# One column block of layer 3 computed inside the attention layer's row loop, with TensorE's work and the queues reordered

## The edit

In the row loop, the first six chunks (of eight) of layer 3's column block 0 are loaded one per group into a free 1 MB buffer (`early`), and TensorE multiplies them in groups 2 to 7, four products a group (`early_product`). The last two chunks are done behind the loop and at the end of the next block's stream. Streaming starts with block 1. The attention product has one accumulator bank (`acc2`) where it had two in turn. On TensorE the four quarters of a tile's turns are split in two halves, with other work placed between or behind them. On ScalarE the first `penalty` moves ahead of the last two kernel passes of layer 1, and one `copy_turned` moves from the third tile of a group to behind the `weights` of the fourth. On GpSimd the fills for layer 3 move ahead of the last block's statistics. VectorE's body for block 0 is written out ahead of its loop, with another count to wait for.

```diff
--- before.py
+++ after.py
@@ -47,6 +47,7 @@
 TURN_LAG = 5
 WIDE = 6
 AHEAD = 2
+EARLY_ROW = 11
 UNITS = ([(c, i) for c in range(NC - 1) for i in range(WIDE)] + [(c, WIDE) for c in range(NC - 1)]
          + [(NC - 1, i) for i in range(WIDE + 1)] + [(c, WIDE + 1) for c in range(NC)])
 NU = len(UNITS)
@@ -143,6 +144,8 @@
 
         PT = [Q[:, 4096 * (u + 1):4096 * (u + 2)].rearrange("p (t i) -> p t i", t=NT // 2) for u in range(3)]
 
+        early = Q[:, 2048:4096]
+
         def turned_part(pair, part):
             return PT[(2 * pair + part) % 3]
 
@@ -173,10 +176,10 @@
         def bank(i, n=1):
             return ps[:, 512 * i:512 * (i + n)]
 
-        def acc(b, off=0, w=BW):
-
-            return ps[:, bass.ds((b % 2) * BW + off, w)]
-
+        def acc(b):
+            return ps[:, bass.ds(((b + 1) % 2) * BW, BW)]
+
+        acc2 = bank(0)
         epi, epi2 = bank(2), bank(7)
         epi_k = epi.rearrange("p (k d) -> p k d", d=P)
         turn = [bank(3, 2).rearrange("p (t i) -> p t i", i=P), bank(5, 2).rearrange("p (t i) -> p t i", i=P)]
@@ -224,6 +227,7 @@
         stream_in = [sem(f"stream_in{u}") for u in range(STREAMS)]
         raw_in = [sem(f"raw_in{u}") for u in range(RAWS)]
         consts = sem("consts")
+        early_in = sem("early_in")
         dconst = sem("dconst")
         chunk_in = [sem(f"chunk_in{c}") for c in range(NC)]
         row_in = [sem(f"row_in{s}") for s in range(RS)]
@@ -335,6 +339,12 @@
             def load_row(r):
                 sp.dma_start(row_of(r), adj_v[:, r, :]).then_inc(row_in[r % RS], 16)
 
+            def load_early(c):
+                if c:
+                    sp.wait_ge(used[3], c)
+                sp.dma_start(early.rearrange("p (t i) -> p t i", t=CT),
+                             adjT_v[:, CT * c:CT * (c + 1), 0:BW]).then_inc(early_in, 16)
+
             for r in range(NT):
                 if r < 2:
                     stream_slot_free(NB * NC - 4 + 2 * r)
@@ -347,11 +357,16 @@
                 else:
                     sp.wait_ge(p_turned, 4 * (r - RS + 1))
                 load_row(r)
+                if r >= EARLY_ROW and (r - EARLY_ROW) % BT == 0:
+                    load_early((r - EARLY_ROW) // BT)
 
             for c in range(NC):
                 sp.wait_ge(p_turned, 4 * (NT - RS + c // 2 + 1))
-                load_chunk(0, c)
-            with sp.Fori(1, NB) as b:
+                load_chunk(1, c)
+                if c == 5:
+                    load_early(NC - 2)
+            load_early(NC - 1)
+            with sp.Fori(2, NB) as b:
                 for c in range(NC):
                     sp.wait_ge(used[3], b * NC + (c + 1 - NC))
                     load_chunk(b, c)
@@ -436,7 +451,7 @@
 
             def stream(b, L, G, src, wait_chunk, hooks, wait_table=None):
 
-                if not isinstance(b, int):
+                if not isinstance(b, int) or b >= 2:
                     pe.wait_ge(acc_copied[L], b - 1)
                 for c in range(NC):
                     wait_chunk(b, c)
@@ -452,7 +467,7 @@
 
             def landed(layers):
 
-                return lambda b, c: pe.wait_ge(chunk_in[c], b * 16 + 16 * (layers * NB + 1))
+                return lambda b, c: pe.wait_ge(chunk_in[c], b * 16 + 16 * layers * NB)
 
             def slot(c, k):
                 return A[:, c, k * BW:(k + 1) * BW]
@@ -541,9 +556,9 @@
                 if k - TURN_LAG in LAST_OF[0:WIDE + 1]:
                     turn_result1(LAST_OF.index(k - TURN_LAG))
 
-            def turn_weights(r):
+            def turn_weights(r, half):
                 pe.wait_ge(p_ok, r + 1)
-                for q in range(4):
+                for q in (2 * half, 2 * half + 1):
                     if 4 * r + q >= 2:
                         pe.wait_ge(pt_ok, r * 4 + (q - 1))
                     for t in range(8):
@@ -556,7 +571,7 @@
                 pe.wait_ge(pt_ok, g * (4 * BT) + (8 * h + 4 + 2 * (part + 1)))
                 src = turned_part(2 * g + h, part)
                 for j in range(NT // 2 * part, NT // 2 * (part + 1)):
-                    mm = nc.tensor.matmul(acc(g, h * 256, 256), Ga[:, j, :], src[:, j - NT // 2 * part, :],
+                    mm = nc.tensor.matmul(acc2[:, h * 256:(h + 1) * 256], Ga[:, j, :], src[:, j - NT // 2 * part, :],
                                           start=j == 0, stop=j == NT - 1)
                 mm.then_inc(m_done, 1)
 
@@ -570,27 +585,48 @@
                     pe.wait_ge(g4_st, b)
                 next_table(2, b, [(epi, W31[:, :]), (epi2, W32[:, :])])
 
+            def early_product(c, k):
+                if k == 0:
+                    pe.wait_ge(early_in, 16 * (c + 1))
+                    pe.wait_ge(g_ok[2], c + 1)
+                mm = nc.tensor.matmul(acc(0), Gb[:, CT * c + k, :], early[:, k * BW:(k + 1) * BW],
+                                      start=c == 0 and k == 0, stop=c == NC - 1 and k == CT - 1)
+                if k == CT - 1:
+                    mm.then_inc(used[3], 1)
+
+            def beside_weights(g, k):
+                if g >= 2:
+                    early_product(g - 2, k)
+
             for g in range(NB):
-                turn_weights(g * BT)
+                turn_weights(g * BT, 0)
                 if g == 0:
                     turn_result1(NB - 1)
                 else:
                     half_block(g - 1, 1, 1)
-                turn_weights(g * BT + 1)
+                turn_weights(g * BT, 1)
+                beside_weights(g, 0)
+                turn_weights(g * BT + 1, 0)
+                if g:
+                    t1_attention(g - 1)
+                beside_weights(g, 1)
+                turn_weights(g * BT + 1, 1)
                 if g == 0:
                     pe.wait_ge(h_rows[1], NB)
                 else:
-                    t1_attention(g - 1)
-                if g > 1:
-                    pe.wait_ge(acc_copied[2], g - 1)
+                    pe.wait_ge(acc_copied[2], g)
                 half_block(g, 0, 0)
-                turn_weights(g * BT + 2)
+                turn_weights(g * BT + 2, 0)
                 half_block(g, 0, 1)
+                turn_weights(g * BT + 2, 1)
                 if g:
                     turn_rows(2, g - 1)
-                turn_weights(g * BT + 3)
+                beside_weights(g, 2)
+                turn_weights(g * BT + 3, 0)
+                beside_weights(g, 3)
                 if g:
                     last_tables(g - 1)
+                turn_weights(g * BT + 3, 1)
                 half_block(g, 1, 0)
             half_block(NB - 1, 1, 1)
 
@@ -612,12 +648,23 @@
                 mm.then_inc(sq_mm, 1)
 
 
-            stream(0, 3, Gb, slot, landed(0),
+            def early_end():
+                pe.wait_ge(g4_st, NB)
+                pe.wait_ge(l3_const, 4)
+                spread_d(0)
+                for k in range(CT):
+                    early_product(NC - 1, k)
+
+            for k in range(CT):
+                early_product(NC - 2, k)
+            pe.wait_ge(acc_copied[2], NB)
+            stream(1, 3, Gb, slot, landed(0),
                    {0: lambda: t1_attention(NB - 1), 3: lambda: turn_rows(2, NB - 1),
-                    5: lambda: last_tables(NB - 1)}, wait_table=lambda c: pe.wait_ge(g_ok[2], c + 1))
-            pe.wait_ge(g4_st, NB)
-            pe.wait_ge(l3_const, 4)
-            with pe.Fori(1, NB) as b:
+                    5: lambda: last_tables(NB - 1), 6: early_end},
+                   wait_table=lambda c: pe.wait_ge(g_ok[2], c + 1))
+            stream(2, 3, Gb, slot, landed(0),
+                   {2: lambda: squares(0), 4: lambda: spread_d(1), 7: lambda: squares(1)})
+            with pe.Fori(3, NB) as b:
                 stream(b, 3, Gb, slot, landed(0),
                        {1: lambda: spread_d(b - 1), 4: lambda: squares(b - 1)})
             spread_d(NB - 1)
@@ -773,6 +820,17 @@
                     act.wait_ge(y_rows[1], i)
                 nc.scalar.activation(yT[:, :], acc1(i), ACT.Copy).then_inc(acc_copied[1], 1)
 
+            def penalty(r):
+                act.wait_ge(row_in[r % RS], 16 * (r // RS + 1))
+                if r >= 2:
+                    act.wait_ge(mx_ok, r - 1)
+                elif r == 1:
+                    act.wait_ge(used[1], LAST_OF_PART0 + 1)
+                else:
+                    act.wait_ge(g_ok[0], NB)
+                    act.wait_ge(deg_mm, NB)
+                nc.scalar.activation(pen[r % 2], row_of(r), ACT.Exp, scale=-STEEP, bias=lnbig_c).then_inc(pen_ok, 1)
+
             act.wait_ge(dconst, 8)
             for k in range(NU):
                 for b in range(NB):
@@ -783,22 +841,13 @@
                     if k == TURNED_AT[b]:
                         copy_turned(0, b)
                 inverse(k)
+                if k == NU - 1:
+                    penalty(0)
                 if k:
                     kernel(k - 1)
                 if k - TURN_LAG - 1 in LAST_OF[0:WIDE + 1]:
                     copy_result1(LAST_OF.index(k - TURN_LAG - 1))
```

(37 more changed lines are left out.)

## The computation

```python
h = jnp.maximum(_layernorm(x), 0.0)
x = x + _L0_gnn_ref(h, adj, W, b)                 # relu([h, adj @ h] @ W.T + b)
h = jnp.maximum(_layernorm(x), 0.0)
x = x + _L1_gnn_ref(h, adj, W, B, mu, sigma)      # exp kernel of adj, times (h @ W + B)
h = jnp.maximum(_layernorm(x), 0.0)
# layer 2
logits = adj * (f1[:, None] + f2[None, :])
bias_mat = -1e9 * (1.0 - (adj > 0))
x = x + softmax(leaky_relu(logits, 0.01) + bias_mat, axis=1) @ h
h = jnp.maximum(_layernorm(x), 0.0)
# layer 3
z = leaky_relu(d[:, None] * (adj @ (d[:, None] * h)) @ W1 + b1, 0.1)
S = top4_of_each_row(exp(-distance(z, z) / 2))
x = x + lap_mul(S + adj, h) @ W2 + b2
```

## Baseline

| what | value |
| --- | --- |
| time, median of 3 | 1815.67 us (1815.29 to 1816.45) |
| profiled execution | 1816.8 us, span 1815.1 us |
| PE / DVE / ACT / POOL busy, share of the span | 91% / 72% / 56% / 17% |
| row loop, 815 to 870 us (55 us): PE / DVE / ACT busy | 46.8 / 54.1 / 46.5 us, granted clock 0.93 |
| layer 3, 1145 to 1200 us (55 us): PE / DVE / ACT busy | 55.0 / 12.6 / 3.5 us, granted clock 1.00, DMA share 0.87 |
| TensorE, 580 to 590 us | idle |

### Profiler output for the unedited kernel

The page is one execution under the profiler, slowest core; times in us unless marked ns, Lnnn a source line. Parts: engine busy times, 40 slices in busy tenths (PEclk is TensorE's granted clock), DMA queues, the critical chain, the costliest instruction groups (busy, mean ns, idle before and its releaser), DMA issues.

```text
span 1815.1 us, 16498 instructions
## 1 busy us (share of the span) xinstructions
PE 1660.2 (91%) x5715; PEld 949.6 (52%) x5732; DVE 1308.6 (72%) x1255; ACT 1015.2 (56%) x819; POOL 316.3 (17%) x241
## 2 busy tenths in 40 slices
PE   5979999999895688789888899999999999999998
PEld 3634444444342577778777764444444444444443
DVE  4798887788878999999999802212299999953331
ACT  2598888887999888788887720000144445500000
POOL 1000000000214101212022103000001010157770
PEclk9989999999998699999899999999999999999999
DMA  9788888887563253334344459888700000099994
GB/s 325 238 290 311 279 284 277 278 291 281 173 206 115 93 186 145 145 140 168 138 163 149 149 191 315 273 285 271 252 0 0 12 0 12 12 309 366 359 363 140
DMA packets 158573, 362.10 MB, mean 199 GB/s; under 512 B 8482, under 2 KB 17570, under 8 KB 154290
## 3 DMA queue, kind: packets, MB, share of 16 engines
q1 hardware_dynamic: 112466, 276.86, 44.0%
q10 hardware_dynamic: 40176, 69.74, 11.7%
q0 software_dynamic: 5872, 14.75, 2.4%
HBM read 355.01 MB, written 6.31 MB: 199 GB/s over the span
## 4 chain that ended last, share of the span: by engine, by line
PE 61%; DVE 16%; issue 11%; ACT 10%; DMA 1%; POOL 1%; SPq 0%; DVEq 0%; ACTq 0%; POOLq 0%
PE ps L446 23%; PE ps L420 11%; PE ps L433 10%; DVE work L1205 6%; PE ps L626 4%; ACT adj_ring L805 4%; PE ps L551 3%; PE ps L559 3%; DVE adj_ring L1133 2%; DVE adj_ring L1130 2%; ACT work_small L801 2%; ACT work L815 1%; DVE work L1209 1%; DVE work L1074 1%; ACT work L801 1%
## 5 line engine op out<-in xcount | busy, mean ns | idle before, releaser
L626 PE MATMUL ps<-work 128*128 128x512 f32 x512 | 261.6, 592 | 1.8 <-issue 0.7
L551 PE MATMUL ps<-ident,adj_ring 128*128 128x128 f32 x1024 | 151.1, 311 | 89.8 <-ACT adj_ring L805 53.5
L420 PE MATMUL ps<-adj_ring,table_a 128*128 128x512 f32 x512 | 230.0, 595 | 1.6 <-DVE table_a L1005 1.6
L559 PE MATMUL ps<-work,table_a 128*128 128x256 f32 x1024 | 227.9, 381 | 2.6 <-ACT table_a L723 2.6
L446 PE MATMUL ps<-adj_ring,table_b 128*128 128x512 f32 x512 | 223.5, 593 | 1.6 <-POOL work L1328 1.6
L446 PE MATMUL ps<-adj_ring,table_a 128*128 128x512 f32 x512 | 221.3, 592 | 0.8 <-ACT table_a L901 0.7
L559 PEld LDWEIGHTS ps<-work,table_a 128*128 128x128 f32 x1024 | 193.3, 191 | 28.4 <-ACT table_a L723 3.0
L433 PE MATMUL ps<-work,table_b 128*128 128x512 f32 x432 | 197.6, 604 | 11.0 <-ACT work L765 11.0
L551 PEld LDWEIGHTS ps<-ident,adj_ring 128*128 128x128 f32 x1024 | 136.1, 161 | 105.1 <-ACT adj_ring L805 56.7
L1298 POOL TENSOR_TENSOR small<-small,columns 128x4 f32<-128x4 f32 x16 | 57.8, 3615 | 638.1 <-DVE small L1025 638.1
L446 PEld LDWEIGHTS ps<-adj_ring,table_a 128*128 128x128 f32 x512 | 96.7, 190 | 120.0 <-issue 120.0
(11 more groups left out here) (169 smaller groups left out, 2145.6 us busy)
## 6 DMA issues: line engine op xcount, KB each, us to landing
adj_ring<-in_adjT SPq DMA_DIRECT2D x192, 1024.0 KB, 6.7
adj_ring<-in_adjT ACTq DMA_DIRECT2D x64, 1024.0 KB, 5.5
adj_ring<-in_adj SPq DMA_DIRECT2D x32, 2048.0 KB, 7.7
work<-in_inlT SPq DMA_DIRECT2D x8, 512.0 KB, 12.8
x_feat<-in_x SPq DMA_DIRECT2D x4, 512.0 KB, 10.9
f_bc<-f_row SPq DMA_DIRECT2D x1, 2048.0 KB
table_plain<-h_stage POOLq DMA_DIRECT2D x8, 256.0 KB, 4.0
table_a<-table_plain POOLq DMA_DIRECT2D x1, 2048.0 KB, 15.4
```

The source lines that it names most:

```text
L420: mm = nc.tensor.matmul(bank(0), Ga[:, CT * c + k, :], A[:, n % STREAMS, k * BW:(k + 1) * BW], start=False, stop=c == NC - 1 and k == CT - 1)
L551: mm = nc.tensor.transpose(turn[q % 2][:, t, :], row_of(r)[:, j * P:(j + 1) * P], ident[:, :])
L559: mm = nc.tensor.matmul(acc(g, h * 256, 256), Ga[:, j, :], src[:, j - NT // 2 * part, :], start=j == 0, stop=j == NT - 1)
L626: nc.tensor.matmul(bank(b), z_st[u], zT[:, j * BW:(j + 1) * BW], start=True, stop=False)
```

## Measured

Run time stayed within half a per cent, up by 0.5%.

| what | before | after |
| --- | --- | --- |
| time, median of 5 | 1816.02 us (1815.29 to 1816.91) | 1825.48 us (1822.86 to 1827.54) |
| ratio | | 1.005, 95% interval 1.0037 to 1.0063 |
| profiled execution | 1816.8 us, span 1815.1 us | 1827.54 us, span 1825.8 us |
| first `weights` to last `weights` of the row loop (starts) | 593.11 to 1036.96 us: 443.9 us | 593.76 to 1072.06 us: 478.3 us |
| last `weights` to the end of the span | 778.1 us | 753.7 us |

The kernel is 0.5% slower. The row loop grew by 34.5 us between its first and last `weights`; everything behind it shrank by 24.4 us. The profiled execution reached the end of layer 1, in code that is the same in both kernels, 2.9 us later than the one before did (the same pass on ScalarE starts at 562.92 us where it started at 559.99 us), so 2.9 of its 10.7 us are not put down to the change.

A forecast was written before the change was run, and what follows sets the result against it. VectorE was taken to pace the row loop and TensorE to bound layer 3. The terms summed as 1815.7 - 5 (penalty) - 22 (layer 3) - 2 (fills) + 25 (loop) = 1812 us, range 1790 to 1829.

The forecast's parts named there:

- The row loop is paced by VectorE: Attention layer's row loop: VectorE sets the pace, busy 54.1 of every 55 us, 57 us per group of four row tiles.
- Four tiles take ScalarE and TensorE about 16, 12.3, 19 and 13.8 us, 61 in all: Row loop: with 7.07 us products between turn halves in two tiles of four, ScalarE and TensorE need 61 us against VectorE's 57.
- The loop loses 4 us a group over six and a half groups: Row loop: the last weights come later, 4 us a group over six and a half groups, 25 us rounded down.
- VectorE holds out while the lateness is under some 6 us: Row loop: VectorE holds out against late ScalarE and TensorE under some 6 us of lateness, but the last weights come later anyway.
- The early penalty gives 5 us: Before the row loop: ScalarE's first penalty, 3.7 us, moves before two kernel passes, so the loop starts about 5 us earlier.
- Layer 3 gives 22 us with the tail, the fills 2 us: Layer 3: 24 of block 0's 32 products leave the TensorE-bound stage, 22 us with tail; GpSimd's fills under TensorE's stream, 2 us.
- The alternative that was named beside the forecast: Row loop: strongest way to the slower side, a cycle of 62 us or more, losing 35 us, ending near 1822 us.

## Review

### Why the prediction was right in its mechanism and wrong in its sign

The main cause of the measured 9.5 us loss: two 7.07 us products stand between the halves of a tile's turns, ScalarE cannot copy the second half until TensorE is through them, and the cycle of these two engines over four tiles goes from no more than VectorE's 57.3 us to 61.3 us. ScalarE waited 8.6 us for VectorE's logits before the change and not at all after it. The row loop gets 34.5 us longer. The change's gains, 24.4 us of them behind the loop, do not pay for it. With those two products put behind the turns, and nothing else undone, the kernel took 1788.52 us against 1815.92 us before; with those two products placed so in the old kernel, and nothing else changed, it took 1874.02 us. The changed kernel's 1825.48 us lie inside the forecast range, but slower than before where 1812 us, slightly faster, was forecast.

Point by point, in the profiled executions:

- *The row loop is paced by VectorE, and waits on the other engines count only beyond its cycle.* Right. With one product between the halves ScalarE waited 84.5 us before its copies and the kernel took 1792.89 us; with none 32.7 us and 1788.52 us; with two 112.9 us and 1825.48 us. The step from one to two costs 33 us, the step from none to one some 4 us, hardly clear of noise.
- *Four tiles take ScalarE and TensorE about 16, 12.3, 19 and 13.8 us, 61 in all.* Right: `weights` starts in the changed kernel lie 15.8, 13.8 and 18.9 us apart, and 14.3 us for the fourth tile (13.3 us in most groups, and the second tile 11.9 to 14.2); seven groups (fourth tile to fourth tile, 643.21 to 1072.06 us) took 61.3 us each. Four of these starts, from the timeline of the changed kernel; the third tile's 18.85 us lie between the last two:
```profile
824.93 3.70 ACT L854 ACTIVATE adj_ring<-adj_ring,small 128x4096 f32<-128x4096 f32 x1
...
839.23 3.75 ACT L854 ACTIVATE adj_ring<-adj_ring,small 128x4096 f32<-128x4096 f32 x1
...
868.89 3.71 ACT L854 ACTIVATE adj_ring<-adj_ring,small 128x4096 f32<-128x4096 f32 x1
...
887.74 3.70 ACT L854 ACTIVATE adj_ring<-adj_ring,small 128x4096 f32<-128x4096 f32 x1
```
- *The loop loses 4 us a group over six and a half groups, rounded down to 25 us because some waits may overlap.* This is the step that failed: the term was 34.5 us. The 4 us a group were right, but there are seven rounds from the first group's fourth tile to the last one's, which makes 28.0 us (the seven groups of before, 636.13 to 1036.96 us, took 57.3 us each). The first group itself, counted as half a group, lost another 6.4 us by its fourth `weights`: it has a product between the halves of its third tile too, and from that tile's `weights` to the next took 21.35 us instead of 13.6. Of these 7.8 us, 6.45 are the wait behind the product between the halves (6.71 us where it was 0.26), and 1.35 the wait before it (3.47 where it was 2.12): the product behind the second tile had run 9.80 us, before the change 8.86, with the granted clock from 620 to 630 us at 0.63 where it was 0.83. The first two tiles, 1.3 us shorter, gave a little back. The rounding, 26 to 25, was the smallest part of the miss.
- *VectorE holds out while the lateness is under some 6 us.* Too generous: it leaves out one of VectorE's waits. VectorE also needs the turned attention result at the third tile, and before the change TensorE was through with turning it at 847.03 us (846.43 plus 0.60) for a VectorE that took it at 847.90 us, 0.9 us of slack, and 0.3 to 2.3 us in the other groups. It is this wait that took 22.4 of VectorE's 31.4 us in the loop. In the sum it changes nothing, since ScalarE never waited for VectorE.
- *The early penalty gives 5 us.* This term was over-sized too, by 2.7 us. The pass started 5.7 us earlier, but the loop hardly used it: ScalarE's first `weights` came only 2.3 us earlier (590.8 us after the 2.9 us are taken off, against 593.11), since 9.3 us of normalised rows and the second penalty stand ahead of it. In the version with both products behind the turns, VectorE's first pass starts 5.7 us earlier and its last 2.6 us (by the same reckoning, 1.7 us off): VectorE waits 3.0 us in the first group for TensorE to turn layer 1's last block, which it had not waited for before.
- *Layer 3 gives 22 us with the tail, the fills 2 us.* Right: from the last `weights` to the end the kernel went from 778.1 to 753.7 us, 24.4 us. How much of it is the fills was not run alone; the wait for GpSimd ahead of layer 3's second block, 1.6 us, is gone.

Summed: 34.5 - 24.4 - 2.3 + 2.9 (late arrival in this execution) = 10.7 us, the difference of the two spans. Against the forecast gain of 4 us, the loop term adds 9.5 us, the penalty 2.7, and the stretch behind the loop gives back 0.4: 7.8 us slower, without the late arrival. The alternative that was named beside the forecast, a cycle of 62 us or more that loses 35 us in the loop and ends near 1822 us, has the right loss and nearly the right time, but not by its cycle: that was 61.3 us, as forecast, and the missing loss came from the count of rounds and from the first group. That the numbers agree so well is luck.

The trap was the reading of TensorE's idle time. TensorE stood idle 89.8 us before turns in the kernel before, some 3 us a tile, and filling that looks free. But a gap of 3 us holds a product of 1 us, as the run with all small work behind (1789.85 us) and the one with it between (1788.52 us) show by being equal; it does not hold one of 7 us. The Trainium skill says of the engines' queues, in TensorE: Matmul & The Clock Gate, section "Architectural detail: the array is 16× 32×32, not 1× 128×128", that ScalarE's and VectorE's are strictly first in, first out. The trace agrees: ScalarE stood 4.74 us before the third quarter's copy while VectorE's logits for the next `weights` had been ready since 846.46 us and it started only at 855.07.

### What to carry to other kernels

When work is to fill a gap of one engine, ask whose in-order queue waits at the gap's far end, and compare the length of the work with that engine's spare time, not with the idle engine's. Add up the cycle of every pair of engines that hand work to and fro; next to nothing shows while it is below the pacing engine's, and every microsecond above it is paid in each round (here 57.8 us a group cost some 4 us in all, 61.3 us a group 37 us, both against the version at VectorE's pace). Count the rounds in which such a loss is paid one by one, the first included: the start of a loop can lose more than a steady round does.

### What the runs showed of the hardware

TensorE's turns don't all run at one speed. In the kernel before with only the two half-block products moved between the halves, the 16 turns of half a tile took 3.67 us in the second tile and 1.91 us in the third (timeline; the number in brackets is the idle time before):
```profile
869.93 3.67 PE L551 MATMUL ps<-ident,adj_ring 128*128 128x128 f32 x16 [4.84 <-ACT adj_ring L807]
...
885.53 1.91 PE L551 MATMUL ps<-ident,adj_ring 128*128 128x128 f32 x16
```
The granted clock of that kernel (stretches, columns as above):
```profile
870.00:872.00 2.00, 2.00 (x10) 2.00 (x11) 1.44 (x3) 2.00 (x1) 0.00 (x0) 0.50 0.88 377
...
876.00:878.00 2.00, 2.00 (x12) 2.00 (x11) 0.00 (x0) 1.02 (x1) 0.00 (x0) 0.51 0.00 0
878.00:880.00 2.00, 2.00 (x14) 1.85 (x13) 1.10 (x4) 1.62 (x2) 0.00 (x0) 1.00 0.67 131
```
After 4.84 us of idle TensorE worked at half the clock, 1.2 GHz, for the turns of the whole tile, and was back at 2.4 GHz by 878 us. In the kernel before, a half-block product (834.62 to 841.69 us) kept TensorE busy until the second tile's turns, and those that start at 841.53 us took 1.91 us. There it was the fourth tile's turns that ran slow, 3.67 us at 869.91 us behind 4.38 us of idle.

The clock does not explain the changed kernel's loss: its turns kept TensorE busy for 143.8 us, less than the 151.1 us before the change, and its half-block products 228.9 us where they had taken 227.9. With both products behind the turns it was 141.0 us, in the old kernel with only the order changed 165.7 us. The mean granted clock over the span was 0.967 before, 0.962 in the changed kernel, 0.971 with both products behind, 0.970 with one of them between, and 0.945 in the old kernel with the new order. What the clock's share is in that last kernel's time was not isolated.
